# Pacing GpSimd's first gather by the columns that the out-degree histogram has counted

## The chip, the cores and the metric

The kernel runs on one core of a Trainium2 chip. Five engines work side by side, each on its own list of instructions, and wait for one another through semaphores: TensorE (PE), VectorE (DVE), ScalarE (ACT), GpSimd (POOL) and SyncE (SP). The metric is the device time of one execution in microseconds (us), measured without the profiler. The kernel before took 2671.24 us, median of 3 runs (2667.08 to 2674.76).

## The reference

Four graph layers are applied to 100000 nodes with 48 features, joined by 25000 directed edges (`src`, `dst`); after each one the result is added to `x` and layer-normalized.

```
L0: m = relu(x[src] + edge_attr_48);  out = (1 + eps) * x + segment_sum(m, dst)
L1: agg = segment_sum(x[src] * rsqrt(max(out_deg, 1))[src], dst) * rsqrt(max(in_deg, 1))
    out = relu(where(in_deg > 0, agg, x) @ W.T + b)
L2: deg = bincount(src);  msg = norm(deg) * x[dst];  out = relu(segment_sum(msg, src) @ W.T + b)
L3: gate from an edge MLP, node types and edge_weight; agg over src, weighted by node_vec[dst]
    out = layernorm(x + agg) * gamma + beta
after each: x = layernorm(x + out)
```

Two things matter here. L0 needs a row of `x` for every edge, `x[src]`. L1 and L2 need the out-degree of every node, that is a histogram of `src`.

## The kernel before, in words

Edges are padded to 128 x 196 (`CE = 196` columns, one edge for each of 128 partitions in a column), nodes to 128 x 784. Edges are handled in 14 groups of `H = 14` columns.

**The first gather (POOL).** `gather_in_place(A["xaux"], XW, srcI)` issues 196 indirect DMAs, one for each column of edges; each brings 128 rows of 52 floats (features, `node_vec`, type) into `XD[:, t, :]`, at L470. The rows of group c add to semaphore `rows<c>`. The gather starts as soon as the edge lists have been loaded (L538) and waits for nothing between its DMAs. POOL then waits for `xa_done` (L540) and issues the second gather, again 196 indirect DMAs at L470, of the rows of `dst` from the table `xa_table`, into the same places; before each group of 14 it waits for `xs_free`, which DVE raises when it has used the first rows. The scatter to `x_with_degree` follows (L507), then gathers and scatters of 196 DMAs each, in all nine such lists up to the end.

**The histogram (ACT, DVE, PE).** For each of the 196 columns, DVE compares an iota of 784 with the column's node number (L1240, `TENSOR_SCALAR`, a one-hot row in bf16) and raises `hot`; ACT makes the one-hot of the partition number, four columns at a time (four `ACTIVATE` at L648, one at L651); PE multiplies the two in two matmuls (psA and psB, L939), which accumulate over all columns, and raises `counted` by one for each column. DVE may reuse one of its four one-hot buffers when `counted` says so (L1239), ACT one of its two when four more columns are counted (L646). PE gives `counted` 4 at the beginning (L930), so after n columns it stands at 4 + n. The one-hots and their operands lie in the tile GX.

**After the histogram.** DVE turns the counts into degrees (L1243 to L1260) and raises `deg_done`. Then SP and ACT rewrite the node table: 28 blocks of 728 KB are loaded into `din` (L340), ACT adds two columns (L636), and SP stores them to `xa_table` (L345); the last store raises `xa_done` (L360). Beside this DVE runs 14 turns of its loop at L1292: turn i waits for `rows<i>` (L1293), adds edge features and gathered rows (L1295), scans, writes back (L1305) and does a part of a bitonic sort (L1113). Then come a dense pass over all nodes (L1342 on `din`, 28 blocks) and a loop that needs the rows of the second gather (L1397 to L1408); ACT stages its results for the scatter (L669), one group at a time as POOL frees the two buffers, and in the same program order evacuates the products of the next dense pass (L611).

Of the kernel before, what the change touches and what calls it, by code (L numbers as in the profile page):

```python
# [12 lines left out]
CE = 196  # L13
# [6 lines left out]
XW = 52  # L20
# [67 lines left out]
def bass_gnn(nc, A, OUT):  # L88
    ALU, ACT, X = mybir.AluOpType, mybir.ActivationFunctionType, mybir.AxisListType.X
    ctx = ExitStack()  # L90
    with ctx:
        def sb(name, shape, dt=F32):
            return ctx.enter_context(nc.sbuf_tensor(name, shape, dt))
# [4 lines left out]
        def sem(name):  # L98
            return ctx.enter_context(nc.semaphore(name))
# [20 lines left out]
        def blk(table, k, w=D):  # L120
# [23 lines left out]
        srcI = sb("srcI", [P, CE], I32)  # L144
# [93 lines left out]
        S = {n: sem(n) for n in (  # L238
            "dve", "act", "pool",
            "look", "flag", "g_ld", "g_ask", "g_turned", "g_dve", "g_pool", "g_sorted", "g_places", "g_fill",  # L240
            "g_rows", "g_trans", "g_copied", "g_ea", "g_st", "g_free",
            "consts", "edges", "ea48", "init", "spread", "returned", "pool_turns", "pe_turns",
            "hot", "lane_ready", "lane_hot", "counted", "deg_done", "col_ready", "xa_ld0", "xa_ld1", "xa_done",
            "ld0", "ld1", "in_free", "out_ready", "st0", "st1", "short_done",
            "centered", "squared", "var_ready", "std_ready",
            "fill0", "fill1", "ring_free", "scanned", "xs_free", "sc0", "sc1", "stage_free",
# [199 lines left out]
        def _(pool):  # L446
# [14 lines left out]

            rows, xs_free = views(*ROWS), views("xs_free")[0]

            def gather_in_place(table, w, of, free=None):

                for c in range(CE // H):
                    if free:
                        pool.wait_ge(free.sem, free.up())
                    for t in range(c * H, c * H + H):
                        pool.indirect_dma_start(  # L470
                            XD[:, t, 0:w], None, table, bass.IndirectOffsetOnAxis(ap=of[:, t:t + 1], axis=0)
                                ).then_inc(rows[c].sem, rows[c].add())
# [63 lines left out]
            with pool.If(unsorted != 0):  # L536
                sort_edges()
            pool.wait_ge(edges.sem, edges.up(5))  # L538
            gather_in_place(A["xaux"], XW, srcI)
            pool.wait_ge(S["xa_done"], 1)  # L540
            gather_in_place(XA, XW, dstI, xs_free)
            pool.wait_ge(idx_ready.sem, idx_ready.up())
            pool.wait_ge(short_done.sem, short_done.up())
# [1228 lines left out]
```

## Time and profile before

| what | us |
|---|---|
| timed, median of 3 | 2671.24 |
| the profiled execution, its span | 3047.5 |
| first gather, first to last issue | 28.0 to 274.8 |
| histogram, first to last one-hot of DVE | 38.3 to 365.8 |
| POOL idle until `xa_done` | 231.0 |
| second gather, first to last issue | 507.1 to 787.3 |

The page gives the profiled execution no other time than its span, from the first to the last instruction. A row of an operation gives its busy time; a wait is listed with the engine that waits, what ended the wait, and the time in total. Semaphore waits of POOL are not busy time, and for an indirect DMA the row shows the making of its descriptors, not the transfer.

### The profile page before, as it was taken

To read this page: it belongs to the slowest core of one execution; us is meant where nothing else is said; L and a number is where in the kernel's file an instruction comes from. 1 tells how busy PE (TensorE), PEld (TensorE's weight loads), DVE (VectorE), ACT (ScalarE), POOL (GpSimd) and SP (SyncE) were. 2 spreads that over 40 slices of the span, in tenths; PEclk is the share of its full clock that TensorE was granted. 3 is DMA by queue.
4 is the path that set the end of the run, shared out by engine and by line. 5 is a ranking of instruction groups with operands and counts; after the bars stand their busy time and mean duration, and the time that the engine had idled before them with its cause. 6 is when DMAs were issued, how large, how long until landed. Compare 5 with 4: busy or idle time off the path is not lost.

```text
span 3047.5 us, 12805 instructions
## 1 busy us (share of the span) xinstructions
PE 633.7 (21%) x2848; PEld 506.5 (17%) x2848; DVE 1926.7 (63%) x2735; ACT 632.0 (21%) x1121; POOL 1858.8 (61%) x1768
## 2 busy tenths in 40 slices
PE   1111600000028875554422100001430000000000
PEld 0000300000028765443422100001330000000000
DVE  2001799999717766754623825997349999948872
ACT  1001800222113332211211101322112223221110
POOL 4774002777766664556175757777556676574776
PEclk8555955555555555666555555555555555555555
DMA  3110086787014433322860193443122223110000
GB/s 118 22 22 13 1 323 231 257 322 269 16 34 142 142 125 103 86 53 55 49 46 13 18 71 114 130 137 119 50 59 72 87 69 103 58 41 9 17 16 15
DMA packets 158467, 276.20 MB, mean 91 GB/s; under 512 B 88601, under 2 KB 113507, under 8 KB 158259
## 3 DMA queue, kind: packets, MB, share of 16 engines
q1 hardware_dynamic: 96675, 206.39, 24.0%
q0 software_dynamic: 56448, 44.23, 8.7%
q10 hardware_dynamic: 5264, 24.74, 2.2%
q8 instruction: 23, 0.38, 0.1%
q14 instruction: 57, 0.47, 0.0%
HBM read 142.41 MB, written 138.17 MB: 92 GB/s over the span
## 4 chain that ended last, share of the span: by engine, by line
DVE 27%; POOL 22%; issue 16%; another core or an unknown queue 12%; PE 8%; DMA 8%; ACT 7%; SPq 0%; ACTq 0%; DVEq 0%; POOLq 0%
POOL XD L470 7%; POOL out L507 7%; POOL x_table L507 3%; POOL ring L457 3%; PE psT L883 2%; DMA din<-x_table 2%; DMA din<-in_xaux 2%; POOL x_with_degree L507 2%; DVE du L1345 2%; DVE var L1351 2%; DVE psS L1342 2%; DVE do L1362 2%; DMA xa_table<-din 2%; DVE sumb L1270 2%
## 5 line engine op out<-in xcount | busy, mean ns | idle before, releaser
L470 POOL DMA_INDIRECT XD<-xa_table,dstI x196 | 222.1, 1133 | 290.5 <-SPq L360 231.0
L507 POOL DMA_INDIRECT x_table<-sumb,put x196 | 212.6, 1085 | 154.7 <-ACT sumb L619 86.5
L457 POOL DMA_INDIRECT ring<-x_with_degree,srcI x196 | 208.2, 1062 | 146.0 <-DVEq L1426 85.1
L592 ACT ACTIVATE sq<-du 128x1344 f32<-128x1344 f32 x129 | 168.9, 1321 | 536.7 <-DVE du L1345 416.5
L457 POOL DMA_INDIRECT ring<-h_by_src,zs x196 | 214.6, 1095 | 104.0 <-issue 63.5
L457 POOL DMA_INDIRECT ring<-x_table,srcI x196 | 199.5, 1018 | 121.1 <-issue 63.2
L507 POOL DMA_INDIRECT x_with_degree<-sumb,put x196 | 209.6, 1070 | 94.0 <-issue 58.1
L507 POOL DMA_INDIRECT out<-sumb,put x196 | 201.9, 1030 | 94.9 <-issue 60.9
L457 POOL DMA_INDIRECT ring<-edge_records,dstI x196 | 202.2, 1032 | 86.8 <-issue 57.6
L470 POOL DMA_INDIRECT XD<-in_xaux,srcI x196 | 187.7, 958 | 87.9 <-issue 60.3
L1240 DVE TENSOR_SCALAR GX<-GX 128x784 bf16<-128x784 int16 x196 | 74.7, 426 | 253.3 <-remote 204.1
L866 PE MATMUL psG<-ident,tail 128*49 128x128 f32 x10 | 4.3, 434 | 941.6 <-DVEq L1045 914.6
L1351 DVE TENSOR_REDUCE var<-sq 128x28 f32<-128x1344 f32 x105 | 159.2, 1551 | 53.9 <-ACT sq L592 46.6
L611 ACT ACTIVATE hT<-psT 97x512 f32<-97x512 f32 (+3 forms) x168 | 89.9, 541 | 398.8 <-PE psT L883 173.6
L866 PEld LDWEIGHTS psG<-ident,tail 128*49 128x49 f32 x10 | 1.5, 155 | 944.1 <-DVEq L1045 895.7
L883 PE MATMUL psT<-ident,din 128*97 128x128 f32 x392 | 103.0, 415 | 249.6 <-DMA din<-x_table 243.9
L883 PEld LDWEIGHTS psT<-ident,din 128*97 128x97 f32 x392 | 83.3, 278 | 252.0 <-DMA din<-x_table 245.8
L939 PE MATMUL psA<-GX 128*128 128x392 bf16 x196 | 74.8, 382 | 237.5 <-issue 175.8
L648 ACT ACTIVATE GX<-GX 128x128 bf16<-128x128 f32 x196 | 62.2, 388 | 253.6 <-remote 206.7
L1270 DVE TENSOR_TENSOR_SCAN sumb<-mask,sub 128x720 f32<-128x720 bf16 x56 | 92.8, 1658 | 16.8 <-ACT mask L577 13.0
L584 ACT ACTIVATE MG<-sumb 128x672 f32<-128x672 f32 x42 | 56.7, 1349 | 137.1 <-DVE sumb L1270 119.6
L883 PE MATMUL psT<-ident,sub 128*96 128x128 f32 x196 | 50.9, 423 | 151.2 <-DVEq L1514 105.1
(322 smaller groups left out, 2907.4 us busy)
## 6 DMA issues: line engine op xcount, KB each, us to landing
din<-in_xaux SPq DMA_DIRECT2D x56, 728.0 KB
xa_table<-din SPq DMA_DIRECT2D x28, 728.0 KB
x_table<-GX SPq DMA_DIRECT2D x28, 686.0 KB
x_with_degree<-GX SPq DMA_DIRECT2D x28, 686.0 KB
din<-x_table SPq DMA_DIRECT2D x28, 686.0 KB
x_table<-do SPq DMA_DIRECT2D x28, 672.0 KB
din<-x_table SPq DMA_DIRECT2D x28, 672.0 KB
out<-do SPq DMA_DIRECT2D x28, 672.0 KB
```

What stands on the lines that cost most here:

```text
L457: pool.indirect_dma_start(ring[:, h, t, 0:w], None, table, bass.IndirectOffsetOnAxis(ap=of[:, c * H + t:c * H + t + 1], axis=0), **skip).t ...
L470: pool.indirect_dma_start(XD[:, t, 0:w], None, table, bass.IndirectOffsetOnAxis(ap=of[:, t:t + 1], axis=0)).then_inc(rows[c].sem, rows[c]. ...
L507: pool.indirect_dma_start(table, bass.IndirectOffsetOnAxis(ap=put[:, c * H + t:c * H + t + 1], axis=0), rows_of[:, h, t, :], None, bounds_ ...
L592: nc.scalar.activation(sq[:, h, :, :], u, ACT.Square).then_inc(S["squared"], 1)
L611: nc.scalar.activation(hT[0:tall, g % 2, 0:w], psT[g % 2][0:tall, 0:w], ACT.Copy).then_inc(S["hT_ready"], 1)
L648: nc.scalar.activation(away[:, a, g, :], lane, ACT.Abs, bias=minus[:, 4 * q + g:4 * q + g + 1], scale=1.0).then_inc(own.sem, own.add())
L883: last = T.transpose(psT[g % 2][0:tall, j * P:(j + 1) * P], rows_of[:, at:at + tall], ident[:, :])
L939: last = T.matmul((psA, psB)[c][:, 0:CN // 2], ohp[:, lane_hot.n % 2, g, :], ohc[:, g, c * (CN // 2):(c + 1) * (CN // 2)], start=start, st ...
L1240: V.tensor_scalar(ohc[:, g, :], iota[:, :], colf[:, bass.ds(i * R + t, 1)], None, ALU.is_equal).then_inc(S["hot"], 1)
L1270: return V.tensor_tensor_scan(sums_row[:, part], mask_row, terms_row[:, part], 0.0, ALU.mult, ALU.add)
L1342: V.tensor_reduce(mean[:, h, :], x, X, ALU.add).then_inc(own.sem, own.add())
L1351: V.tensor_reduce(var[:, h, :], sq[:, h, :, :], X, ALU.add).then_inc(S["var_ready"], 1)
```

## The change

Before each of the indirect DMAs 0 to 65 of the first gather POOL now waits until `counted` has reached 4 + 3t, which means until 3t columns of the histogram are counted. DMA 0 waits for the 4 that PE gives at the beginning, DMA 65 for 195 columns. DMAs 66 to 195 have no wait of their own. Nothing else is changed.

```diff
-            def gather_in_place(table, w, of, free=None):
+            def gather_in_place(table, w, of, free=None, beside=None):
 
                 for c in range(CE // H):
                     if free:
                         pool.wait_ge(free.sem, free.up())
                     for t in range(c * H, c * H + H):
+                        if beside and 3 * t < CE:
+                            pool.wait_ge(beside, 4 + 3 * t)
                         pool.indirect_dma_start(
...
             pool.wait_ge(edges.sem, edges.up(5))
-            gather_in_place(A["xaux"], XW, srcI)
+            gather_in_place(A["xaux"], XW, srcI, beside=S["counted"])
             pool.wait_ge(S["xa_done"], 1)
```

## Rows read from the trace of the kernel before

**Rows 1.** Waits of the whole execution: who, for whom, us in total, times, longest.

```profile
POOL XD L470 <- SPq L360: 231.0, 1, 231.0
DVE GX L1240 <- remote: 204.1, 41, 6.6
```

**Rows 2.** Source lines: duration ns min/median/max, first and last start us.

```profile
L1240 DVE TENSOR_SCALAR GX<-GX x196: 404/420/617, 38.3 to 365.8; 128x784 bf16<-128x784 int16 x196
...
L470 POOL DMA_INDIRECT XD<-in_xaux,srcI x196: 943/947/1240, 28.0 to 274.8; - x196
L470 POOL DMA_INDIRECT XD<-xa_table,dstI x196: 943/948/2322, 507.1 to 787.3; - x196
```

**Rows 3.** Busy time in stretches: us, engines (instructions), PEclk, DMA share, GB/s.

```profile
38.00:46.00 8.00, 5.29 (x20) 2.32 (x20) 4.22 (x11) 5.62 (x15) 5.87 (x8) 1.00 0.84 277
28.00:303.00 275.00, 45.63 (x118) 8.96 (x118) 33.87 (x88) 28.71 (x76) 187.70 (x196) 0.54 0.19 41
303.00:367.00 64.00, 52.36 (x275) 24.78 (x275) 49.04 (x138) 62.33 (x171) 0.00 (x0) 0.97 0.00 1
...
384.00:507.00 123.00, 8.19 (x24) 3.46 (x24) 113.35 (x313) 9.88 (x53) 0.00 (x0) 0.50 0.88 328
100.00:150.00 50.00, 7.73 (x19) 1.20 (x18) 3.94 (x9) 3.81 (x10) 37.80 (x41) 0.50 0.16 22
```

**Rows 4.** Timeline of PE and DVE beside the gather: start, us, operation, idle before.

```profile
99.39 0.51 PE L939 MATMUL psA<-GX 128*128 128x392 bf16 x1 [5.47 <-issue]
99.70 0.53 PE L939 MATMUL psB<-GX 128*128 128x392 bf16 x1
...
103.81 0.42 DVE L1240 TENSOR_SCALAR GX<-GX 128x784 bf16<-128x784 int16 x1 [4.47 <-remote]
```

**Rows 5.** Timeline of POOL, PE and DVE after the gather's last issue.

```profile
274.81 1.24 POOL L470 DMA_INDIRECT XD<-in_xaux,srcI  x1 [0.86 <-issue]
...
288.75 0.53 PE L939 MATMUL psB<-GX 128*128 128x392 bf16 x1
...
293.60 0.42 DVE L1240 TENSOR_SCALAR GX<-GX 128x784 bf16<-128x784 int16 x1 [5.20 <-remote]
```

**Rows 6.** Shares of the chain of waits by line, 303 us to the end.

```profile
by line: issue 16.0%; POOL XD L470 8.1%; POOL out L507 7.3%; another core or an unknown queue 6.0%; POOL x_table L507 3.5%; POOL ring L457 3.1%; PE psT L883 2.7%; DMA din<-x_table 2.4%; DMA din<-in_xaux 2.4%; POOL x_with_degree L507 2.2%; D
```

**Rows 7.** Timeline of the histogram at full pace: ACT and DVE.

```profile
312.23 0.63 ACT L651 ACTIVATE GX<-GX 128x512 bf16<-128x512 bf16 x1
312.76 1.26 ACT L648 ACTIVATE GX<-GX 128x128 bf16<-128x128 f32 x4
...
314.59 0.39 ACT L648 ACTIVATE GX<-GX 128x128 bf16<-128x128 f32 x1
...
364.81 1.42 DVE L1240 TENSOR_SCALAR GX<-GX 128x784 bf16<-128x784 int16 x4 [0.41 <-PE psB L939]
```

**Rows 8.** Second gather beside DVE's loop, 507 to 541 us.

```profile
L470 POOL DMA_INDIRECT XD<-xa_table,dstI x24: 943/972/2263, 507.1 to 540.9; - x24
```

**Rows 9.** DVE's loop, the last store of the table, and ACT's staging.

```profile
L1295 DVE TENSOR_TENSOR sub<-MG,XD x14: 1298/1304/1311, 383.4 to 526.5; 128x672 f32<-128x672 f32 x14
...
503.54 3.24 DMA xa_table<-din
...
L1342 DVE TENSOR_REDUCE mu<-din x28: 1540/1548/1554, 541.6 to 725.7; 128x28 f32<-128x1344 f32 x28
...
867.04 0.77 ACT L669 ACTIVATE sumb<-XD 128x672 f32<-128x672 f32 x1 [16.98 <-POOLq L513]
```

**Rows 10.** Start of the histogram: DVE and POOL.

```profile
38.30 1.53 DVE L1240 TENSOR_SCALAR GX<-GX 128x784 bf16<-128x784 int16 x4
...
38.37 0.95 POOL L470 DMA_INDIRECT XD<-in_xaux,srcI  x1 [0.30 <-issue]
39.62 1.03 POOL L470 DMA_INDIRECT XD<-in_xaux,srcI  x1 [0.30 <-issue]
```

## The prediction

> **What bounds the kernel now.** I read the waits first. The longest that one instruction causes in the early part is POOL's: 231.0 us until `xa_done`, before the second gather [rows 1]. By this view the first gather has 231 us to spare, and what sets the second gather's start is the histogram, which runs from 38.3 to 366 us [rows 2]. Next I read the stretches, because 204.1 us of DVE's time in the histogram go to waits whose releaser isn't known [rows 1]. From 28 to 303 us PE ran 118 matmuls, two of them not of the histogram, so 58 columns in 265 us from 38.3 on. From 303 to 367 us it counted the other 138 in 64 us, 0.46 us each [rows 3]. Ten times as slow beside the gather: that is what the change goes at.
>
> The timeline shows where the time is lost. The second matmul of a column is over at 99.70 + 0.53 = 100.23, and DVE, which only waits for `counted`, goes on at 103.81 [rows 4]. So PE's semaphore arrives 3.6 us late. The engines themselves aren't slower: L1240 takes 0.42 us here and 0.36 us (1.42 for four) at full pace [rows 4, 7]. And it goes on when the gather is over: the last DMA is issued at 274.8, DVE still waits from 288.4 to 293.60, with PE done at 289.28, and the pace comes back only at 303 [rows 5, 3]. Something that the gather fills empties for 27 us more, while hardly any data move.
>
> **Does this stall exist in the timed runs?** Here I choose, and the sign hangs on it. The profiled execution is 3047.5 - 2671.2 = 376.3 us longer than the median of the timed runs; no sum that starts from the span gives a timed result unless this is explained. Two parts explain it. After 303 us, waits for an unknown releaser fill 6.0% of 2745 us of the chain, 165 us [rows 6]. If the histogram ran at 0.46 us per column from the start, the second gather would start at the end of the first, at 296 us by the sum below, and not at 507.1: 211 us. Together 376. With the stall left in the histogram only 165 of the 376 would be covered. So I take these late semaphores to be a price of recording, absent when nothing is recorded. The Trainium skill, page "NOTIFIC — the notification-queue block", section 7.1, says that the block's internal pipeline always holds back its producers rather than lose a record; by that rule the stall belongs to the profiler, and the rows agree in that it outlasts the traffic, though none shows the records.
>
> **The timed run before, rebuilt from rows.** DVE started 11 one-hots by 46 us [rows 3], so ten are counted by then. The rest at 0.46 us: 186 x 0.46 = 86, histogram over at 132. ACT sets this pace, with four L648 and one L651 every 1.83 us (312.76 to 314.59) [rows 7], and gathers don't touch it. From the last count (366.2) DVE's loop starts 17.2 us later (383.4) and `xa_done` is up 140.9 us later (507.1) [rows 2, 9]. In the timed run: loop at 149, `xa_done` at 273. The 123 us of table traffic hold 0.88 of the DMA engines, a gather alone 0.16 [rows 3]; beside each other this is 1.04, so up to 16% or 20 us more: `xa_done` between 273 and 292.
> The gather: (274.8 - 28.0) / 195 = 1.27 us per DMA [rows 2], and beside DVE's loop 23 steps in 33.8 us, 1.47 us [rows 8]. By 149 us (149 - 28) / 1.27 = 96 are issued, the other 100 at 1.47 take 147: end at 296. So in the timed run the gather is not 231 us early but ends at or just after `xa_done`. It bounds.
>
> **The change, part by part.**
> Pacing, t = 1 to 65: three columns take 3 x 0.46 = 1.38 us, a DMA by itself 1.27, so POOL waits 0.11 us each time in the timed run. The start: DMA 0 goes nearly as before, DMA 1 needs three counted columns, at about 41.5 instead of 29.3. Both are in one number: DMA 65 needs 195 columns, 131 us. Without the waits (131 - 28) / 1.27 = 81 are out by then; with them 65. POOL is 16 DMAs behind.
> After it: by 149 us (149 - 131) / 1.27 = 14 more, 80 issued. The other 116 at 1.47 take 170: end at 319, +23 us. Behind the waiting instruction stand POOL's whole list and, through `rows<c>`, DVE's turns: turn 13 would begin at 149 + (526.5 - 383.4) = 292 [rows 9], its rows now come at 319.
> The 66 wait instructions themselves: POOL's gap between two DMAs is 0.30 us with no wait in it [rows 10]; I put them within that gap, where an excess of 0.1 us would vanish in the pacing.
> What is saved: fewer DMAs beside the histogram shorten L1240 from 0.42 to 0.36 at most, hidden, since ACT sets the pace. Nothing in the timed run.
> Bounds of the delay. Upper: all by the row 1.47, 23 us. Lower: all at 1.27 after the histogram: before ends at 276, `xa_done` at 292 covers it, after ends at 297: 5 us. If instead fast L1240s slowed the gathers to 1.47 already before the change, 72 are out at 131 against 65, and 10 us or so remain. I take 19 us, near the upper end, because the 24 gathers of rows 8 stand beside just this loop.
> The Trainium skill, "SBUF — State Buffer", section "SBUF: two separate sides", states that a DVE operation in a two-port mode locks GpSimd out of the port that it writes descriptors through. By it the gathers would starve while L1240 is busy 1.42 of 1.83 us, the waits would cost little, and the sum would be near 10 us. The trace speaks against a lock: the gather of 38.37 took 0.95 us wholly beside four one-hots (38.30 to 39.83), the next 1.03 [rows 10].
>
> **Does the delay reach the end?** The second gather starts when the first ends. It issued its last DMA at 787.3, 46 us after DVE's dense pass was through its 28 blocks (725.7 + some 15) [rows 2, 9]; POOL is the later one, and in the timed run more so, as its second gather starts beside the end of DVE's loop, not 34 us before it. The scatter follows at once, and ACT's staging, with the next dense pass behind it in program order, waits for POOL until 867 [rows 9]. From there on the sequence is the same in both kernels, shifted. I count the delay in full: 2671 + 19 = 2690 us.
> Against the span the sum is another: there the stall is real. With one DMA per three columns it should shrink; a histogram between 0.46 and 0.85 us per column is over at 132 to 205, `xa_done` by 292 to 346, the first gather at 319 to 390, the span 117 to 188 us shorter. A profile that gets faster and a time that gets slower is what I expect.
>
> **The rivals.**
> *The stall is real in the timed runs (faster).* For it: the trace shows it, 231 us of slack. Against: the 376 us. Its place is the start of the second gather; it decides from the point where that start lies after 319 in the timed run before. In full (507) it is worth 117 to 188 us, about 2520. In part: if gaps that the chain calls "issue" beside PE account for up to 60 of the 376, 151 us are left for the histogram, the start was at 356, and 356 - 319 = 37 us are won: 2634 to 2663.
> *Hidden (no change).* If the table traffic or a slightly slowed histogram holds `xa_done` to 311 or later, up to 327, the 19 us fall into slack: 2671. For it: `xa_done` at 292 is only 4 us ahead of the gather's end. Against: the DMA share would have to cost twice what it can by the rows.
> *The waits do nothing.* One DMA per 1.38 us is nearly POOL's own pace, so the spacing is no spacing in a fast histogram, and the time is lost mostly at the start and by 0.11 us a step. If gathers before were as slow as that anyway, 5 to 10 us remain; this lies within the forecast's range and, below 8 us, with "no change".
>
> **How the numbers follow.** Forecast, slower by 5 to 24 us: 0.61. Hidden or too small to tell: 0.15. Stall partly real: 0.17. Fully real: 0.07. 0.3% is 8 us, about what a measurement of this kernel can tell from no change. Faster 0.24, same 0.16, slower 0.60 (one hundredth of the forecast's low end goes to "same"). The forecast's own range is 2676 to 2697; the range for 8 in 10 leaves out the full stall and the tails: 2632 to 2706.
>
> **What would show it.** In the profile after: PE's `counted` no longer late by 3 us but for stretches, the histogram over before 205 us, the second gather starting right at the end of the first (a wait for `xa_done` near nothing), between 319 and 390. The span should be shorter by more than 100 us. The forecast is wrong if the timed median falls with the span; then the stall was not the profiler's. It is wrong in size if the first gather's later DMAs run at 1.27 and not 1.47 beside DVE's loop, or if POOL still waits for `xa_done` after its gather.

## The result and the profile after

The changed kernel takes 2688.71 us (2683.92 to 2694.16, 7 runs), the kernel before 2671.24 (2667.08 to 2679.89, 7 runs): ratio 1.0071, 95% interval 1.0057 to 1.0085. It is slower by 17.5 us; 2690 was predicted, with 2676 to 2697 as the range of the forecast itself.

First the source lines of the changed kernel (duration ns min/median/max, first and last start in us), which answer to [rows 2]:

```profile
L1242 DVE TENSOR_SCALAR GX<-GX x196: 403/419/514, 37.8 to 128.6; 128x784 bf16<-128x784 int16 x196
```

```profile
L472 POOL DMA_INDIRECT XD<-in_xaux,srcI x196: 940/985/2405, 32.8 to 314.3; - x196
L472 POOL DMA_INDIRECT XD<-xa_table,dstI x196: 940/947/2262, 315.6 to 594.5; - x196
```

The histogram is over at 129, not at 366, and POOL issues the second gather's first DMA 1.25 us after the first gather's last, without a wait for `xa_done`. The span of this execution is 2690.6 us, its own time 2692.48. So the profiled span fell by 357 us while the median rose by 17: read against the profile of before alone, the change looks like a gain of 12%.

The page of the changed kernel, chain of waits by engine:

```profile
POOL 40%; DVE 26%; issue 14%; DMA 7%; ACT 7%; PE 5%; SPq 1%; ACTq 0%; DVEq 0%; POOLq 0%
```

No releaser is unknown any more, where 6.0% of the chain after 303 us was [rows 6], and POOL leads with 40%. Neither is the change's doing: the second record of the kernel before, below, has no unknown releaser either, and POOL leads there with 39%.

Stretches of the changed kernel (us, busy time and instructions of PE, PEld, DVE, ACT, POOL, then PEclk, DMA share, GB/s):

```profile
46.00:131.00 85.00, 68.61 (x370) 32.70 (x368) 66.53 (x184) 82.62 (x227) 61.73 (x63) 1.00 0.15 21
131.00:150.00 19.00, 0.57 (x2) 0.26 (x2) 16.51 (x20) 1.60 (x5) 15.04 (x14) 0.62 0.25 69
150.00:300.00 150.00, 8.96 (x26) 3.75 (x26) 125.76 (x337) 9.75 (x52) 117.70 (x107) 0.50 0.83 291
```

From 46 to 131 us ACT is busy 82.6 of 85 us: it sets the histogram's pace, as in [rows 7]. TensorE is granted the full clock (1.00, 2.4 GHz) throughout it, with PE busy 68.6 of 85 us; beside the late semaphores it had half (0.50, 1.2 GHz, from 100 to 150 us, with PE busy 7.7 of 50 us) [rows 3]. POOL issues 63 DMAs in these 85 us, then 14, then 107 in 150 us.

POOL's first instructions in the changed kernel (start, us, operation, idle before and its releaser):

```profile
32.81 1.10 POOL L472 DMA_INDIRECT XD<-in_xaux,srcI  x1 [32.35 <-PEq L932]
42.20 1.02 POOL L472 DMA_INDIRECT XD<-in_xaux,srcI  x1 [8.29 <-PE psB L941]
44.01 1.00 POOL L472 DMA_INDIRECT XD<-in_xaux,srcI  x1 [0.79 <-PE psB L941]
45.47 1.01 POOL L472 DMA_INDIRECT XD<-in_xaux,srcI  x1 [0.45 <-PE psB L941]
46.79 0.95 POOL L472 DMA_INDIRECT XD<-in_xaux,srcI  x1 [0.30 <-issue]
```

DMA 0 waits until PE has given the first 4, DMA 1 for three counted columns, until 42.20; in the kernel before DMA 1 goes at 29.1 to 29.4 (its two records). From then on a wait adds 0.1 to 0.5 us to the usual gap of 0.30, when it adds anything.

### The profile page after: what moved, and what is told of

It reads as the page before. It is cut to its first block, busy times and chain, and to the rows that moved or that the text cites. A ratio compares the mean times of both kernels' runs of the same rounds, so it can differ in the third digit from the quotient of the medians.

```text
span 2690.6 us, 12806 instructions
## 1 busy us (share of the span) xinstructions
PE 570.0 (21%) x2848; PEld 484.6 (18%) x2848; DVE 1925.1 (72%) x2735; ACT 630.2 (23%) x1121; POOL 1879.1 (70%) x1768
## 4 chain that ended last, share of the span: by engine, by line
POOL 40%; DVE 26%; issue 14%; DMA 7%; ACT 7%; PE 5%; SPq 1%; ACTq 0%; DVEq 0%; POOLq 0%
POOL XD L472 14%; POOL ring L457 12%; POOL out L509 7%; POOL x_table L509 5%; DMA x_table<-sumb,put 3%; DVE do L1364 3%; DVE var L1353 2%; DVE du L1347 2%; DMA din<-x_table 2%; POOL x_with_degree L509 2%; ACT GX L650 2%; DVE psS L1344 2%; PE psT L885 2%; DVE du L1585 2%; DVE du L1588 2%
## 5 line engine op out<-in xcount | busy, mean ns | idle before, releaser
L472 POOL DMA_INDIRECT XD<-in_xaux,srcI x196 | 210.0, 1072 | 104.8 <-issue 44.5
L899 PE MATMUL psO<-w1c,hT 98*128 98x96 f32 x224 | 45.9, 373 | 127.6 <-ACT hT L613 127.6
L941 PE MATMUL psA<-GX 128*128 128x392 bf16 x196 | 65.6, 334 | 23.6 <-ACT GX L653 18.5
```

The source lines that it names most:

```text
L472: pool.indirect_dma_start(XD[:, t, 0:w], None, table, bass.IndirectOffsetOnAxis(ap=of[:, t:t + 1], axis=0)).then_inc(rows[c].sem, rows[c]. ...
L941: last = T.matmul((psA, psB)[c][:, 0:CN // 2], ohp[:, lane_hot.n % 2, g, :], ohc[:, g, c * (CN // 2):(c + 1) * (CN // 2)], start=start, st ...
```

## The experiments

Times are medians; the kernel before ran beside each group, at 2669.9, 2670.4 and 2671.5 us. "End" is the start of the first gather's last DMA in the profiled run, "next" that of the second gather's first. "Own time" is the time of that same profiled run, so the last column compares two numbers of one execution; the column before it takes "next" from a single execution and the time from a median.

| kernel | end | next | time | time - next | own time | own - next |
|---|---|---|---|---|---|---|
| before, again | 295.3 | 296.6 | 2669.98 | 2373.4 | 2675.11 | 2378.5 |
| before, gather starts early | 274.1 | 280.9 | 2661.06 | 2380.2 | 2656.30 | 2375.4 |
| the same, paced by three | 313.8 | 315.1 | 2688.49 | 2373.4 | 2689.05 | 2374.0 |
| before, waits for `srcI` alone | 292.7 | 293.9 | 2669.81 | 2375.9 | 2676.58 | 2382.7 |
| before, copy on ScalarE | 293.1 | 301.3 | 2676.25 | 2375.0 | 2678.94 | 2377.6 |
| copy and `srcI` together | 290.1 | 301.7 | 2675.07 | 2373.4 | 2666.70 | 2365.0 |
| one DMA per two columns | 307.4 | 308.7 | 2682.24 | 2373.5 | 2682.24 | 2373.5 |
| only DMAs 0 and 1 wait | 307.8 | 309.0 | 2682.66 | 2373.7 | 2678.47 | 2369.5 |
| per three: the change | 314.3 | 315.6 | 2688.71 | 2373.1 | 2692.48 | 2376.9 |
| one wait, at DMA 65 | 313.8 | 315.0 | 2689.62 | 2374.6 | 2688.66 | 2373.7 |
| one DMA per four columns | 331.8 | 333.0 | 2708.55 | 2375.6 | 2711.13 | 2378.1 |

These columns are the main finding. The second gather starts anywhere from 281 to 333 us, and within one execution 2365 to 2383 us follow, 2375 in the mean, with no trend: some 2375 us follow wherever it starts. The medians give 2373 to 2376 (2380 in one case, below), but that they agree so closely is in part chance. Single executions of one kernel scatter by some 15 us (the kernel before: 2665 to 2680), so in either column a difference of a few us means nothing.

### The kernel before, recorded again

No edit.

> The kernel before, unchanged, recorded again. Theory A (the late semaphores are not part of the timed runs): the span of this record lies near 2670 us, the histogram takes about 92 us (0.46 us per column), the first gather ends at 285 to 300 us and the second starts within 5 us of it, and xa_done comes no later than that. Theory B (the stall is there whenever the gather runs unpaced): the histogram again ends after 300 us, the second gather starts near 507 us and the span is near 3047 us, while the time of the runs stays at 2671. If the span is near 2670 with every instruction recorded all the same, recording alone does not cause the stall, and that part of the prediction's reason is wrong.

Ratio 0.9996 (0.9985 to 1.0008). The profiled execution has a span of 2673.2 us and 12805 instructions, as many as in the profile of before. Its source lines and the stretch of the histogram:

```profile
L1240 DVE TENSOR_SCALAR GX<-GX x196: 403/419/674, 38.0 to 129.4; 128x784 bf16<-128x784 int16 x196
```

```profile
L470 POOL DMA_INDIRECT XD<-in_xaux,srcI x196: 940/961/2264, 27.7 to 295.3; - x196
L470 POOL DMA_INDIRECT XD<-xa_table,dstI x196: 940/947/2260, 296.6 to 576.2; - x196
```

```profile
46.00:131.00 85.00, 68.77 (x371) 32.75 (x369) 68.20 (x183) 83.28 (x229) 65.19 (x66) 1.00 0.16 22
```

This is the proper profile of before. Both parts of the prediction's 376 us can be read off it: the second gather starts 210.5 us earlier (296.6 against 507.1), and from there to the end 2376.6 us pass against 2540.4, 163.8 less. The histogram ends at 130 us with the gather running freely beside it, and the second gather starts at 296.6, where the prediction had put it (296). Theory B has fallen. But so has a part of theory A as the prediction gave it: this execution was recorded instruction by instruction, too, and has no late semaphore. The stall of 3047.5 us is no price of recording as such; it belongs to that one execution. Nor can "recorded" be set against "not recorded" by these runs: for each timed run after it the record lists a span of its core too, 1.7 to 2.0 us below its time.

There is one more difference between the two records. The issues of the first gather as the profile lists them (line, count, median us to landing), in the first record and in the second:

```profile
XD<-in_xaux,srcI POOLq DMA_INDIRECT x196
```

```profile
XD<-in_xaux,srcI POOLq DMA_INDIRECT x196, 3.9
```

In the first record no indirect DMA and no transfer over 98 KB has a time to landing. Its trace holds all 12805 instructions but only 22454 updates of semaphores, where the second holds 39591 and the ten other traces 39604 to 39632; from 50 to 150 us, beside the gather, the DMAs' updates number 122 against 1216. So the one execution with late semaphores is also the one whose record lost updates, most of all beside the gather. Whether whatever lost them also held back the engines stays open: it came back in none of the runs, so there was nothing to take away.

### Only the first two DMAs wait

```diff
-                        if beside and 3 * t < CE:
+                        if beside and t < 2:
```

> Only indirect DMAs 0 and 1 wait (for 0 and 3 counted columns), the others go freely. In the changed kernel DMA 1 goes at 42.2 us, in the kernel before at 29.3, so the start alone is worth 13 us of the 17.5 that were measured: 2684 us if the late start carries the loss. Rival: the pacing between DMAs carries it (0.11 us by 64 is 7 us, or more if gathers without waits run at less than 1.27 us): then 2675 to 2679.

2682.66 us, ratio 1.0049 (1.0032 to 1.0066): +12.8 us. The late start alone carries nearly three quarters of the loss.

### One DMA per two and per four columns

```diff
-                        if beside and 3 * t < CE:
-                            pool.wait_ge(beside, 4 + 3 * t)
+                        if beside and 2 * t < CE:
+                            pool.wait_ge(beside, 4 + 2 * t)
```

> One DMA per two counted columns (0.92 us of histogram per DMA, less than POOL's own 1.27): the waits bind only at the first few DMAs. Expected like the start alone, less about 1 us: 2682 us. Rival, that the waits themselves cost: 98 of them at 0.1 us or more would show as 10 us above the kernel with two waits.

2682.24 us, ratio 1.0052 (1.0034 to 1.0070). With 98 waits it is as fast as with two, so a wait that is already met costs nothing that can be told here. The trace agrees: only DMAs 0 and 1 wait long, and where POOL passes a wait that is met its gap stays 0.30 us.

With 4 in place of 2:

> One DMA per four counted columns: DMA 48 needs 192 columns, at about 130 us, where the kernel before has issued some 80. POOL is 31 to 33 DMAs behind, at 1.27 to 1.47 us each 40 to 48 us; all of it should reach the end: 2711 to 2719 us. Rival (the delay is partly taken up by a wait of POOL later on, for xa_done or for rows): less than 2700.

2708.55 us, ratio 1.0138 (1.0114 to 1.0162): +38.7 us, 2.5 us below the expected range and far above the rival's 2700. POOL issues 47 DMAs from 46 to 131 us where it issues 66 before:

```profile
46.00:131.00 85.00, 68.42 (x368) 32.70 (x368) 69.39 (x183) 82.49 (x227) 48.26 (x47) 1.00 0.12 16
```

ACT and PE are as busy as in the kernel before (83.28 and 68.77). Fewer gathers beside it make the histogram no faster.

### One wait, at DMA 65

```diff
-                        if beside and 3 * t < CE:
+                        if beside and t == 65:
```

> No pacing: POOL issues DMAs 0 to 64 freely and waits once, at DMA 65, for 195 counted columns. If only POOL's place in its list at the end of the histogram counts (65 DMAs out at about 130 us), the first gather ends at 314 us as in the changed kernel and the time is 2687 to 2690 us. Rival: the spacing itself costs or saves something (through the DMAs' landing, or VectorE's pace): then 2680 or less, or above 2695.

2689.62 us, ratio 1.0069 (1.0055 to 1.0083). POOL, in this kernel, where its wait ends:

```profile
131.15 0.94 POOL L472 DMA_INDIRECT XD<-in_xaux,srcI  x1 [18.97 <-PE psB L941]
```

A full pace and then 19 us of idleness cost as much as 65 small waits. What counts, to within a microsecond or so, is where POOL stands when the histogram ends; how it got there does not.

### The copy on ScalarE

In DVE's loop the copy of the scanned sums back to MG is taken out, and ACT does it between its two-column updates of the table, turn i after pair i, from turn 7 on one pair later. Turn i of DVE's loop in turn waits until ACT has copied the sums of turn i - 1.

```diff
+                for i in {7: (), 13: (12, 13)}.get(k // 2, (k // 2 if k < 14 else k // 2 - 1,)):
+                    act.wait_ge(S["d_scan"], i + 1)
+                    nc.scalar.activation(M[:, bass.ds(i * H, H), :],
+                                         sums[:, 0, :, 1:H + 1].rearrange("p d c -> p c d"), ACT.Copy
+                                         ).then_inc(S["d_back"], 1)
...
-                one(V.tensor_copy(M[:, cols, :], sums[:, 0, :, 1:H + 1].rearrange("p d c -> p c d")))
+                dve.sem_inc(S["d_scan"], 1)
```

> The kernel before, with VectorE's copy of the scanned sums back to MG (0.73 us, 14 times, beside the gather) moved to ScalarE. Theory: indirect DMAs that meet this copy take 1.6 to 2.3 us instead of 0.95; without it the first gather's second half runs at about 1.36 us per DMA instead of 1.45 and ends at 285 to 288 us, where xa_done (284 to 288) begins to bind: 2660 to 2663 us. Rival: the gathers aren't slowed by this copy but by something else (the scan, the sort), the gather still ends at 294 or later: 2667 to 2671 us. Third: ScalarE's added waits push xa_done beyond 296: above 2671.

2676.25 us, ratio 1.0020 (1.0010 to 1.0030): slower. The third case came. Waits of this kernel from 140 to 302 us (who, for whom, us in total, times, longest), and POOL's step from one gather to the next:

```profile
ACT MG L659 <- DVEq L1312: 46.7, 6, 24.3
```

```profile
293.14 0.96 POOL L470 DMA_INDIRECT XD<-in_xaux,srcI  x1 [0.30 <-issue]
301.35 1.10 POOL L470 DMA_INDIRECT XD<-xa_table,dstI  x1 [7.25 <-SPq L360]
```

ACT waited 46.7 us for DVE's scans, the table was late, and `xa_done` took the gather's place as the last to come. The gather itself ended only 2 us earlier (293.1 against 295.3).

The traces show why so little came of it. First the second record of the kernel before, then this kernel (start, us, operation):

```profile
267.93 1.66 DVE L1270 TENSOR_TENSOR_SCAN sumb<-mask,sub 128x720 f32<-128x720 bf16 x1
...
268.32 2.26 POOL L470 DMA_INDIRECT XD<-in_xaux,srcI  x1 [0.30 <-issue]
...
269.74 0.73 DVE L1305 COPY MG<-sumb 128x672 f32<-128x672 f32 x1
```

```profile
280.64 1.66 DVE L1275 TENSOR_TENSOR_SCAN sumb<-mask,sub 128x720 f32<-128x720 bf16 x1
281.04 2.02 POOL L470 DMA_INDIRECT XD<-in_xaux,srcI  x1 [0.30 <-issue]
```

With the copy, the DMA ends 0.12 us after the copy's end, and it does so at all 13 copies that run beside the gather, whether it takes 1.56 or 2.26 us. Without the copy it still ends 0.75 us after the scan's end, again at all 13. So DVE's copy does hold back POOL's DMA, but the scan before it holds the same DMA already, and taking the copy away frees it only 0.24 us sooner. The subtraction at the head of each turn (L1295) does the like: where it holds a DMA, that DMA ends 0.7 us after it. In the second record 22 of the 103 DMAs issued after 149 us take over 1.2 us, 16 us more in all than at 0.95 us each, and every one of them overlaps DVE's instructions from L1295 to L1305 or the scan. Taking several of these away at once was not tried.

The run serves as the test of the other branch: `xa_done` passes to the end like the gather, and before the change it was only some 12 us early.

### The gather waits for `srcI` alone

```diff
+                sp.dma_start(srcI[:, :], src[1:EP + 1].rearrange("(p c) -> p c", p=P)).then_inc(S["src_in"], 16)
...
-            pool.wait_ge(edges.sem, edges.up(5))
+            pool.wait_ge(S["src_in"], 16)
```

> The kernel before, but the first gather waits only for the load of srcI, the first of the five edge loads, and not for all five. It starts 1.5 to 2 us earlier, and since nothing between the first gather and the end takes up a shift (xa_done is 12 us early), the time falls by as much: 2668 us. Rival (slack somewhere): 2670.

2669.81 us, ratio 0.9993 (0.9982 to 1.0003): inconclusive, it cannot tell 2668 from 2670. The gather starts at 25.6 and ends 2.6 us earlier, an effect of the size of the interval.

Both edits together:

> The two edits together. If xa_done binds from about 285 us on, the second gather cannot start before that and the gains don't add: 2659 to 2662 us. If they add in full, 2 us below the kernel with the copy on ScalarE.

2675.07 us, ratio 1.0019 (1.0009 to 1.0029); both expectations were missed, since both counted on a gain from the copy. `xa_done` sets the second gather's start, at 301.7, and the earlier gather (290.1) gains nothing.

### An early start

`srcI` is loaded as the fourth transfer of the kernel and the gather waits for it alone, and the test for sorted edges runs on DVE and PE before they wait for the constants.

```diff
-            pe.wait_ge(S["consts"], 16 * 25)
-            pe.wait_ge(S["init"], 1)
+            pe.wait_ge(S["ident_in"], 16)
...
             flip()
+            pe.wait_ge(S["consts"], 16 * 24)
+            pe.wait_ge(S["init"], 1)
             pe.wait_ge(S["flag"], 1)
```

> The kernel before with the first gather started earlier: srcI is loaded among the first transfers, and the test whether the edges are sorted no longer waits for all constants. POOL should begin its gather at 9 to 10 us instead of 27.7, VectorE's histogram at about 30 instead of 38. The gather then ends near 278 us, xa_done comes near 276, the second gather starts at 277 to 280 instead of 296.6. If POOL's place is what carries to the end, the time is 16 to 20 us lower: 2650 to 2655 us. Rival (xa_done does not come earlier, 284, because the table traffic sets it): 2657 to 2660. Rival (slack behind the second gather takes it up): above 2662.

2661.06 us, ratio 0.9963 (0.9948 to 0.9977), the best of all and faster than both kernels. The gather starts at 8.07, but the histogram does not come earlier (first one-hot at 39.5). Its step between the gathers:

```profile
274.05 0.95 POOL L474 DMA_INDIRECT XD<-in_xaux,srcI  x1 [0.30 <-issue]
280.93 1.01 POOL L474 DMA_INDIRECT XD<-xa_table,dstI  x1 [5.93 <-SPq L364]
```

By its mechanism the first rival of that expectation held, though the median lies 1 us above its range: `xa_done` stops the gain at 281. The second gather's start moved by 15.7 us, the median by 10.4 (6 to 14 by the interval). The profiled run was the fastest of five, 2656.30 us, and in it nothing is lost behind that start: 2375.4 us follow. The slower four have no trace, so where their 3 to 7 us go stays open.

The same with the change on top:

> The same early start, with the change's waits on top. DMA 65 again needs 195 counted columns, at about 123 us, so POOL is 8 us earlier there than in the changed kernel and 24 DMAs behind the kernel without waits: first gather over at about 305 us, 2679 to 2682 us. The waits then cost 27 us or so instead of 18, because the loss is the distance between POOL's own place and the histogram's, not a fixed price.

2688.49 us, ratio 1.0056 (1.0039 to 1.0073). The absolute time was missed, since the histogram did not move; the difference was not: on this kernel the same waits cost 27.4 us. They tie POOL to the histogram and take away the whole early start, and the time is again that of the changed kernel.

## Why the prediction was right

**What bounds.** Right, and it is the step on which the sign hung: the 231 us of slack in the waits did not exist in the timed runs. The rebuilt sum put the second gather's start at 296; the record without the stall has 296.6. The two terms that explained the 376 us, 211 and 165, are 210.5 and 163.8 there.

**Why the stall was not in the timed runs.** The reason was wrong in its form. "A price of recording, absent when nothing is recorded" does not hold: the second record of the same kernel was taken in as much detail and has no stall. That recording can bring it about where it loses updates, as it did in the first, stays possible and is not shown. The accounting held because it used only the difference of two times, not its cause. The rule cited for it from the Trainium skill (page "NOTIFIC — the notification-queue block", section 7.1) is not shown at work by any run here: the one trace with the stall did lose updates, 22454 of some 39600 left, so records were lost in it, and not only held back.

**The count.** It was put at 132 us and is over at 129 to 130 in both kernels, with ACT busy 97% or more of the stretch. `xa_done` was put between 273 and 292: SP's next transfer after it goes at 283.7 in the second record. That "gathers don't touch" ACT's pace was assumed from rows without a gather beside them, and it came out so.

**The pacing.** POOL was to be 16 DMAs behind at 131 us. By then 80 are issued in the kernel before and 66 in the changed one, 14 behind. Of the loss the start alone makes 12.8 us by the medians (12.5 by the gather's end); the pacing adds 4.7 (6.5). The prediction had them in one number.

**The rest of the gather.** 1.47 us per DMA beside DVE's loop was near: 107 DMAs in 150 us are 1.40. The gather was to end at 319, +23; it ends at 314.3, +19.0. The chosen 19 was no result of the sum, only a value taken near its upper end, so that it was hit to the microsecond is luck. What made the loss smaller than the sum's 23 is the smaller lag at 131 us, two DMAs or 3 us, and for the rest the 1.40. The reason given for 1.47, DVE's loop, was right: its instructions on f32 rows hold the DMAs, as the traces beside the run with the copy on ScalarE showed.

**Does it reach the end?** Yes, in full: 19.0 us later at the second gather, 17.5 us in the median; over the eleven runs of the table the remainder is 2375 us in the mean, without a trend.

**The rivals.** A real stall in the timed runs: none, the kernel before has 2665 to 2680 us in all of them and a trace without it. Hidden behind `xa_done`: it was 12 us too early for that. The waits doing nothing: the spacing itself is close to it (98 waits cost no more than two), but the late start isn't. The lock of the port between DVE and GpSimd, which the prediction took from the Trainium skill ("SBUF — State Buffer", section "SBUF: two separate sides") and by which the loss would have been 10 us: POOL issues 66 DMAs in 85 us, 1.29 us each, while DVE makes one-hots for 68 of them; beside a mostly idle DVE it was 1.27 [rows 2]. The lock is not to be seen at this line, L1240. It would be wrong to take it for absent in this kernel, as the prediction's words "the trace speaks against a lock" suggest: beside DVE's loop the trace agrees with it, at all 13 copies, where the DMA ends 0.12 us after the copy.

**The profile forecast.** A span shorter by 117 to 188 us was expected, and it fell by 357: the terms took a stall that is weakened, and it was absent. Whether pacing would weaken it in an execution that has it, no run shows.

## What to carry to other kernels

Compare the profiled span with the timed median before reading any slack; where they differ by 14%, find the wait that makes up the difference, or record the kernel again, before building on what it shows. Look too whether the record is whole: here the landing times of the large transfers were missing from the page from the start. A gather that "runs along" while others work is free only as long as something else ends later: here it ended 12 us after the other condition, and what was taken from its beginning came back at the end of the kernel (DMA 1 issued 13 us later, 12.8 us in the median). A wait that ties an engine with the longest list to a stage that starts later costs the difference of the two starts first of all.

## What the runs showed of the hardware that was not expected

One execution in which PE's semaphores came 3 to 5 us late beside indirect DMAs, and for 27 us after them, stands against all others of the same program, 2665 to 2680 us in every timed run against a span of 3047.5; a second trace shows no late semaphore, and the first is the only one whose record lost updates. Making the descriptors of an indirect DMA beside DVE's f32 scan and copy takes 1.56 or 2.26 us in place of 0.95 and ends 0.12 us after the copy, 13 times of 13, while beside the bf16 one-hots of L1240 it takes 0.94 to 1.1. And 98 semaphore waits on POOL, all but the first two met when they are reached, cannot be told from two (2682.24 and 2682.66 us).
